# Attention kernel in float32: one vector instruction takes the score maxima of two heads instead of one, with new tables of the issue order

**Profile.** The page is one execution under the profiler, slowest core; times in us unless marked ns, Lnnn a source line. Parts: engine busy times, 40 slices in busy tenths (PEclk is TensorE's granted clock), DMA queues, the critical chain, the costliest instruction groups (busy, mean ns, idle before and its releaser), DMA issues.

```text
span 742.2 us, 13196 instructions
## 1 busy us (share of the span) xinstructions
PE 674.3 (91%) x5482; PEld 530.8 (72%) x5482; DVE 406.9 (55%) x837; ACT 360.5 (49%) x715; POOL 107.6 (14%) x140
## 2 busy tenths in 40 slices
PE   5997998789999999999889889887999999999995
PEld 4886765468796777778667777654788967776984
DVE  2778536665584555341457873547566745545315
ACT  4522453559542666553433324435483445676424
POOL 0100001552000333200001000025410002332000
PEclk9995999979999999999989969989699999999998
DMA  8142000100131000050400200012020210000000
GB/s 285 48 176 86 2 2 29 57 23 11 69 127 45 1 2 1 1 192 1 185 29 1 83 4 2 2 29 79 1 79 1 87 84 1 2 1 1 1 1 28
DMA packets 6842, 34.47 MB, mean 46 GB/s; under 512 B 1536, under 2 KB 3072, under 8 KB 5248
## 3 DMA queue, kind: packets, MB, share of 16 engines
q1 hardware_dynamic: 5344, 26.78, 9.9%
q10 hardware_dynamic: 1440, 6.86, 2.6%
HBM read 32.59 MB, written 1.05 MB: 45 GB/s over the span
## 4 chain that ended last, share of the span: by engine, by line
PE 79%; DVE 13%; ACT 5%; issue 2%; DMA 1%; SPq 0%; POOL 0%; DVEq 0%; POOLq 0%; ACTq 0%
PE ps_A L947 5%; PE ps_B L947 5%; PE ps_A L734 5%; PE ps_B L734 4%; PE ps_A L910 3%; PE ps_B L910 3%; PE ps_B L1024 3%; PE ps_A L1024 3%; PE ps_A L1062 2%; PE ps_B L1062 2%; PE ps_B L1074 2%; PE ps_A L1074 2%; PE ps_A L1103 2%; PE ps_A L858 2%; PE ps_A L1092 2%
## 5 line engine op out<-in xcount | busy, mean ns | idle before, releaser
L1716 DVE TENSOR_REDUCE max_B<-ps_B 128x2 f32<-128x512 f32 x64 | 40.4, 684 | 20.7 <-PE ps_B L873 10.9
L1197 ACT ACT_TABLE_LOAD x39 | 50.0, 1283 | 0.7
L1716 DVE TENSOR_REDUCE max_A<-ps_A 128x2 f32<-128x512 f32 x64 | 39.9, 683 | 12.4 <-PE ps_A L873 7.6
L563 POOL TENSOR_TENSOR xv_A<-big_A 128x256 f32<-128x256 f32 x24 | 17.4, 732 | 199.7 <-ACT big_A L1379 105.4
L563 POOL TENSOR_TENSOR xv_B<-big_B 128x256 f32<-128x256 f32 x24 | 18.0, 756 | 187.0 <-ACT big_B L1379 99.5
L910 PE MATMUL ps_A<-q_A,kz_A 64*128 64x256 f32 (+1 forms) x320 | 33.3, 321 | 3.4 <-ACT big_A L1379 2.1
L1379 ACT ACTIVATE big_A<-ps_A 128x384 f32<-128x384 f32 (+1 forms) x48 | 23.6, 542 | 26.1 <-PE ps_A L921 26.0
L910 PE MATMUL ps_B<-q_B,kz_B 64*128 64x256 f32 (+1 forms) x320 | 32.5, 313 | 4.0 <-ACT big_B L1379 3.3
L734 PE MATMUL ps_B<-q_B,kz_B 128*128 128x256 f32 x264 | 35.1, 289 | 1.0 <-DVE q_B L1605 1.0
L734 PE MATMUL ps_A<-q_A,kz_A 128*128 128x256 f32 x264 | 36.0, 298 | 0.0
L734 PEld LDWEIGHTS ps_A<-q_A,kz_A 128*128 128x128 f32 x264 | 34.3, 203 | 1.8 <-issue 1.5
(11 more groups left out here) (411 smaller groups left out, 1643.0 us busy)
## 6 DMA issues: line engine op xcount, KB each, us to landing
ffn_w<-in_l1m SPq DMA_DIRECT2D x2, 3072.0 KB, 10.4
ffn_w<-in_l2f SPq DMA_DIRECT2D x2, 3072.0 KB, 10.2
attn_w<-in_l1a SPq DMA_DIRECT2D x2, 2048.0 KB, 9.6
v_B<-in_l1d ACTq DMA_DIRECT2D x2, 1408.0 KB, 6.0
v_A<-in_l1d ACTq DMA_DIRECT2D x2, 1408.0 KB, 6.0
attn_w<-in_l2q SPq DMA_DIRECT2D x2, 1024.0 KB, 5.0
attn_w<-in_l2q SPq DMA_DIRECT2D x4, 512.0 KB, 4.7
v_A<-in_gm SPq DMA_DIRECT2D x2, 512.0 KB, 5.7
```

Of the source, the lines that this page charges most:

```text
L563: nc.gpsimd.tensor_tensor(L.key_sums(a, i), p[:, 0:S], p[:, S:2 * S], ALU.add)\
L1197: nc.scalar.preload_act_table_set(name)
L1716: last = nc.vector.tensor_reduce(mx[:, :, h], L.ps[:, h % 4, :].rearrange("p (q k) -> p q k", q=ST), AX.X, ALU.max)
```

**Timings so far.**

| | before |
|---|---|
| median of three runs | 741.35 us (741.29 to 744.04) |
| span of the profiled execution | 742.2 us |
| TensorE busy | 674.3 us, 91% |
| VectorE busy | 406.9 us, 55%, 837 instructions |
| ScalarE busy | 360.5 us, 49% |
| GpSimd busy | 107.6 us, 14% |
| mean granted TensorE clock | 0.945 of full speed |
| chain that ended last | PE 79%, DVE 13%, ACT 5%, issue 2%, DMA 1% |

**Computes.**

```python
def sdpa(q, k, v, causal):
    scale = 1.0 / np.sqrt(q.shape[-1])
    scores = jnp.einsum('bhqd,bhkd->bhqk', q * scale, k)
    if causal:
        mask = jnp.tril(jnp.ones((q.shape[-2], k.shape[-2]), dtype=bool))
        scores = jnp.where(mask, scores, jnp.finfo(jnp.float32).min)
    p = jax.nn.softmax(scores.astype(jnp.float32), axis=-1).astype(q.dtype)
    return jnp.einsum('bhqk,bhkd->bhqd', p, v)
...
sim = jnp.einsum('bhid,bhjd->bhij', q, k)
sim = jnp.where(media_mask[:, None, None, :], sim, neg_inf)
attn = jax.nn.softmax(sim, axis=-1)
out = jnp.einsum('bhij,bhjd->bhid', attn, v)
```

**Patch.**

`maxima` takes two heads a call. The banks of both heads are read through one access pattern, and both columns of `max` are written: one instruction of 128 x 1024 for a cross or latent pair, and for a self pair one of 2 x 128 keys and one of 2 x 256 keys. It waits for the scores of the second head of the pair, raises `max_ready` by two, and yields once a pair. Since there are fewer pieces, the tables of all four engines are new; nothing else in the program differs, and the bytes moved, the matmuls and the elements reduced are the same in number.

```diff
 ORDER = {
     "PE": [
-        0, 1, 2, 1, 1, 1, 2, 3, 2, 1, 1, 2, 4, 2, 3, 7, 3, 1, 3, 1, 1, 2, 1, 6, 1, 1, 1, 1, 2, 1, 1, 3, 2,
...
+        1, 1, 1, 1, 1, 1, 2, 1, 1, 2, 1, 1, 1, 2, 3, 1, 1, 1, 3, 3, 1, 4, 2, 1, 2, 1, 3, 6, 1, 4, 2, 1, 2, 3,
...
     "ACT": [
...
     "DVE": [
...
     "POOL": [
-        1, 2, 1, 16, 16, 8, 8, 9, 10, 1, 16, 16, 8, 8, 8, 8],
+        0, 1, 1, 1, 1, 16, 16, 8, 8, 8, 1, 1, 8, 1, 17, 16, 8, 8, 9, 9,
+    ],
 }
...
                 def maxima(L, block, h):
                     a, h0, heads = BLOCKS[block]
                     mx = L.max[:, 0:ST * heads].rearrange("p (q h) -> p q h", q=ST)
-                    dve.wait_ge(*L.scores.at(it, a * HEADS + h0 + h + 1))
+                    pair = L.ps[:, h % 4:h % 4 + 2, :]
+                    dve.wait_ge(*L.scores.at(it, a * HEADS + h0 + h + 2))
                     if a == SELF:
-                        nc.vector.tensor_reduce(mx[:, 0:1, h], L.ps[:, h % 4, 0:P], AX.X, ALU.max)
-                        last = nc.vector.tensor_reduce(mx[:, 1:2, h], L.ps[:, h % 4, S:2 * S], AX.X, ALU.max)
+                        nc.vector.tensor_reduce(mx[:, 0, h:h + 2], pair[:, :, 0:P], AX.X, ALU.max)
+                        last = nc.vector.tensor_reduce(mx[:, 1, h:h + 2], pair[:, :, S:2 * S], AX.X, ALU.max)
                     else:
-                        last = nc.vector.tensor_reduce(mx[:, :, h], L.ps[:, h % 4, :].rearrange(
-                            "p (q k) -> p q k", q=ST), AX.X, ALU.max)
-                    last.then_inc(L.max_ready.sem, 1)
-                    yield
-                    if h < heads - 1:
+                        last = nc.vector.tensor_reduce(mx[:, :, h:h + 2], pair.rearrange(
+                            "p h (q k) -> p q h k", q=ST), AX.X, ALU.max)
+                    last.then_inc(L.max_ready.sem, 2)
+                    yield
+                    if h < heads - 2:
                         return
...
                 def all_maxima(block):
-                    for h in range(BLOCKS[block][2]):
+                    for h in range(0, BLOCKS[block][2], 2):
                         yield from maxima(L, block, h)
```

More of the change, by code:

```diff
@@ L140 @@
     "PE": [
[10 rows of a table removed]
-    "ACT": [
[6 rows of a table removed]
-    "DVE": [
[6 rows of a table removed]
[11 rows of a table added]
+    ],
+    "ACT": [
[6 rows of a table added]
+    ],
+    "DVE": [
[5 rows of a table added]
+    ],
     "POOL": [
-        1, 2, 1, 16, 16, 8, 8, 9, 10, 1, 16, 16, 8, 8, 8, 8],
+        0, 1, 1, 1, 1, 16, 16, 8, 8, 8, 1, 1, 8, 1, 17, 16, 8, 8, 9, 9,
+    ],
 }
```

**Outcome.** The kernel now needs 0.78% less time.

The changed kernel takes 737.85 us (median of 13 runs, 735.04 to 740.79); the kernel before took 743.5 us in the same comparison (13 runs, 741.29 to 748.49). The ratio is 0.9922, with a 95% interval of 0.99 to 0.9944: about 0.8% faster.

A forecast was written before the change was run, and what follows sets the result against it. TensorE was taken to bound the kernel, busy for 91% of the span. Faster maxima would remove 6 to 7 us of its 9.5 us of waits, some returning as waits for ScalarE: 5 us counted, 736.4 us, range 729 to 744.

The forecast's parts named there:

- The forecast time: Whole kernel: 5 us counted as saved, giving 736.4 us, range 729 to 744; faster by over 0.5% had chance 0.57.
- TensorE bounds the kernel, VectorE limits where maxima are taken: Whole span: TensorE busy for 91%; where a block's maxima are taken, VectorE busy 39 of 50 us (400 to 450 us).
- VectorE loses 19 us: Maxima reductions: 9.2 us saved over 32 self pairs and 9.5 us over 64 cross or latent pairs, of VectorE's 407.
- the fixed 150 ns: Each VectorE reduction: an estimated fixed cost beside about 1.05 ns an element; merging a cross or latent pair saves 0.15 us.
- 6 to 7 us go of the 9.5 us: TensorE's waits on maxima: most of 6.2 us (second self reduction) and perhaps a third of 3.3 (lane A's split maxima) go.
- The new tables add scatter of several us either way: Issue order of every engine: moved pieces add scatter of several us either way, with no gain or loss counted.
- The strongest way to the other side: Merged pairs free both banks together, TensorE waits for the other lane: 0.5 us in each of 16 stages, 749 us; slower 0.17.

**Why the prediction was right in its number and wrong in its cause.**

The main cause of the measured gain (743.5 to 737.85 us, ratio 0.9922) is the new table of the issue order, in the first of the two passes, and not the merged instruction. With the new order and one head an instruction the kernel took 739.0 us (0.9947); with the merged instruction and the old order it took 742.3 us against 743.47, which can't be told from no change (0.9986, interval 0.9965 to 1.0008; its share is about 1.2 us of medians with either order). With the merged instruction and the new order in the first pass alone it took 736.1 us (0.9909), in the second pass alone 742.95 (0.9993).

- *The forecast time.* It was 5 us less than 741.35, that is 0.67% faster; measured were 0.78%. The size came out by luck, by two errors that cancelled: too much was given to the instruction and nothing but scatter to the order.
- *TensorE bounds the kernel, VectorE limits where maxima are taken.* Right. In the first self block, from 55 to 70 us, VectorE is busy for 14.6 of 15 us.
- *VectorE loses 19 us.* This term was mis-sized: with the merged instruction alone its busy time fell by 6.4 us, from 406.9 to 400.5. The durations of the merged reductions came as forecast (1,220 ns for a cross pair, 420 and 682 ns for a self pair). The error was to add durations, although reductions in a row overlap. The trace before already showed reductions that start 0.33 us after one that takes 0.41 us, so part of the fixed 150 ns was hidden, and what a pair saved from start to start was 0.10 us and not 0.15 (cross), 0.13 and not 0.29 (self); over the whole trace a cross or latent pair saved 0.07 us. The Trainium skill ("VectorE: DVE Perf Modes", section "The DRAIN you can't avoid") states that the next operation doesn't start until the pipeline is empty, but earlier where it isn't held. The traces show the second: the next reduction starts about 80 ns before the recorded end of the one before. The same page's advice (section "Rules for kernel authors") to keep the number of operations small, and not that of semaphores, has the right sign here, but an operation less is worth less than the durations say.
- *6 to 7 us go of the 9.5 us that TensorE waits for the second self reduction and for lane A's split maxima.* This is the step that failed. It took the time that VectorE saves in a block to be taken off TensorE's waits one for one. With the merged instruction alone the three waits fell from 9.5 to 8.4 us, and the time by 1.2 us of medians, within the noise. A likely reason, which no run separates: a pair's two banks come free together, after both heads' scores, so the little that VectorE gains a pair hardly reaches the matmul that waits for a bank.
- *The new tables add scatter of several us either way.* This was the term to estimate, and it was left at zero. It is worth 4.5 us of medians (743.47 to 739.0).
- *The strongest way to the other side*, one instruction for two heads making TensorE wait for the other lane, did not come: merged with the old order the kernel is not slower.

What the new order does is shown in part. It isn't its 8 saved activation-table loads (10.3 us of ScalarE): with a copy for SiLU both orders load 18 tables, and the new one is still 3.0 us faster, while the old one gained nothing from 22 loads fewer (742.46 us with the copy, 742.3 without). Of 5.5 us in mean span, 3.7 go with a higher mean granted clock, 0.9562 in place of 0.9466; since TensorE is either at full or at half clock, twice the missing share of the span is its time at half clock, 79 us before and 64 us after. This is a regression over executions; no run changed the clock alone. And no single stretch carries the gain: the new order up to 125 us gave 0.9987, that from 125 to 193 us 0.9986, each with the merged instruction, the whole first pass 0.9909. The rest doesn't lie behind 200 us: from 199 to 367 us, at full clock in all eleven traces, the kernels with the new order are only about 1 us faster (167.6 to 167.8 us for 168.4 to 168.8). Why the two stretches before it gain together and not apart stays open; the traces show only that the time at half clock in them differs (one trace each: 10 us with the new order in the first pass alone, 34 in the changed kernel, 27 to 31 with the old order).

**What to carry to other kernels.**

When a change comes with a new instruction order, the order is a term of its own: run old order with new instruction and new order with old instruction before either is credited. Count the saving of merged vector instructions from start to start in a row of them, not from their durations, and count a wait as removable only by what arrives earlier at the engine that waits. A cost that can be provoked by adding it (8 loads, 8.7 us) isn't thereby a cost that was being paid: take it away in the kernel before as well.

**What the hardware showed beside this.**

- An activation-table load takes 1.283 us, and here the next activation starts at its recorded end (170.94 + 1.28, then 172.24 in the kernel before):

```profile
170.94 1.28 ACT L1197 ACT_TABLE_LOAD   x1
172.24 0.38 ACT L1412 ACTIVATE probs_B<-ps_B 128x256 f32<-128x256 f32 x1
```

- The same kernel gets different clocks from execution to execution: the changed one from 0.949 (spans of 737.8 and 738.6 us) to 0.965 (732.9 us). So the order shifts the mean, and doesn't fix the value. From 55 to 70 us, in the first self block, four of the five traces with the old order there have a mean granted clock of 0.64 to 0.67, the fifth 0.83; the six with the new order have 0.60, 0.76, 0.88 and three times 1.00. The changed kernel, and the one with the new order in the first pass alone:

```profile
55.00:70.00 15.00, 10.71 (x110) 8.96 (x112) 13.71 (x29) 3.08 (x6) 0.00 (x0) 0.60 0.29 106
```

```profile
55.00:70.00 15.00, 10.05 (x146) 7.93 (x146) 13.56 (x29) 3.94 (x8) 0.00 (x0) 1.00 0.25 100
```

  Where the clock fell, at about 59 us in the kernel before, TensorE stood idle for 1.7 us (57.9 to 59.6). VectorE is busy for over 13 us of these 15 in each trace, so part of what the half clock costs there TensorE would have waited for anyway. The traces bear that out: from 61 to 86 us in the kernel before, between points where the same matmuls have been run, the changed kernel takes 23.7 us with 14 us at half clock, and the three traces at full clock with the same order take 21.4. The 14 us cost 2.3, where matmuls alone, at twice their time, would have lost an estimated 7.
